# Edge-network layers of the next block moved behind degree products and mixing in TensorE's step of the edge pass

### What is the reference?

```python
h = silu(edge_attr @ fc_w1 / sqrt(8))          # 100000 x 64
h = silu(h @ fc_w2 / sqrt(64))
w = h @ fc_w3 / sqrt(64)                       # 100000 x 256, then scaled by edge_sh
deg = segment_sum(ones, src)                   # the degree products
# mixing branch on the nodes (Q, K, V made earlier)
msg = einsum(Q, KV, Z) * L;  msg = layernorm(msg @ Wm)
h2 = relu(concat([x, msg]) @ W1) @ W2;  out = x + layernorm(h2)
```

### What does the change do?

In TensorE's program of the edge pass, `prep` moves from between `weights` and `degrees` to the end of the step, behind `mix.pe`. No instruction is added or removed, no buffer changes, and the programs of the other engines stay as they are.

```diff
                     for d in range(DUOS):
                         if not last or d + AHEAD < DUOS:
                             weights(*duo_ahead(b, j, d))
+                        degrees(b, j, d)
+                        mix.pe(pe, b, j, d, pre=(up_silu, (b if last else b + 1) * 4 + 3), **mixing)
                         if not last and 1 <= d < 6:
                             prep(b + 1, 1 - j, d - 1)
-                        degrees(b, j, d)
-                        mix.pe(pe, b, j, d, pre=(up_silu, (b if last else b + 1) * 4 + 3), **mixing)
```

### What does the profiler show before the change?

The page is one execution under the profiler, slowest core; times in us unless marked ns, Lnnn a source line. Parts: engine busy times, 40 slices in busy tenths (PEclk is TensorE's granted clock), DMA queues, the critical chain, the costliest instruction groups (busy, mean ns, idle before and its releaser), DMA issues. The chain is left out here.

```text
span 3386.7 us, 57809 instructions
## 1 busy us (share of the span) xinstructions
PE 2832.7 (84%) x11573; PEld 1666.1 (49%) x11627; DVE 2223.6 (66%) x6386; ACT 1816.9 (54%) x4317; POOL 2019.2 (60%) x1957
## 2 busy tenths in 40 slices
PE   1888788888888988879888888898887865899997
PEld 0776455555555555543333333333333754566564
DVE  3999556555555555559898888889887774223222
ACT  6444455555455455547777777777776233222322
POOL 4443576677677676757777777777776125322221
PEclk9999789899899898989999999999999755899998
DMA  7444233333333333346665656566667232221310
GB/s 183 149 153 155 87 125 117 111 115 115 113 112 117 117 117 110 117 134 202 195 200 192 193 191 197 194 201 200 195 199 162 69 122 99 76 68 61 105 60 9
DMA packets 239407, 460.31 MB, mean 136 GB/s; under 512 B 54390, under 2 KB 153994, under 8 KB 239096
## 3 DMA queue, kind: packets, MB, share of 16 engines
q0 software_dynamic: 88240, 239.90, 21.8%
q1 hardware_dynamic: 149510, 218.82, 20.3%
q10 hardware_dynamic: 1600, 0.92, 0.1%
HBM read 291.03 MB, written 175.17 MB: 138 GB/s over the span
## 5 line engine op out<-in xcount | busy, mean ns | idle before, releaser
L1164 PE MATMUL s_pO<-s_msg,s_eq 128*128 128x512 f32 x1664 | 906.5, 627 | 150.6 <-DVE s_msg L1135 102.1
L1041 POOL DMA_INDIRECT s_y<-ytab,s_w x832 | 870.6, 1046 | 264.7 <-issue 232.8
L784 POOL DMA_INDIRECT rec<-e_rec,e_place x784 | 787.7, 1005 | 329.2 <-issue 203.4
L1086 ACT COPY sums<-s_pO x832 | 481.8, 579 | 280.8 <-PE s_pO L1164 265.1
L1164 PEld LDWEIGHTS s_pO<-s_msg,s_eq 128*128 128x128 f32 x1664 | 295.5, 194 | 545.8 <-issue 531.8
L873 DVE TENSOR_SCALAR e_rec<-e_pW,e_shb 128x128 f32<-128x128 f32 x392 | 136.2, 347 | 360.5 <-PE e_pW L941 358.9
L818 ACT ACTIVATE e_rec<-e_pW,e_shb 128x128 f32<-128x128 f32 x392 | 143.8, 367 | 367.2 <-PE e_pW L941 364.5
L1125 DVE TENSOR_TENSOR s_ev<-s_y,s_w 128x384 f32<-128x384 f32 x416 | 229.6, 552 | 149.9 <-DMA s_y<-ytab,s_w 134.3
L1160 PE MATMUL s_pO<-s_zero_b 128*128 128x512 bf16 x780 | 301.6, 387 | 0.0
L941 PE MATMUL e_pW<-e_fc,e_h 64*128 64x256 f32 x1568 | 299.0, 461 | 2.7 <-issue 2.7
L1067 ACT ACTIVATE s_eq<-iota,s_w 128x128 f32<-128x128 f32 x832 | 288.2, 396 | 9.8 <-DMA s_w<-rec 9.8
(11 more groups left out here) (310 smaller groups left out, 5144.4 us busy)
## 6 DMA issues: line engine op xcount, KB each, us to landing
s_w<-rec SPq DMA_DIRECT2D x208, 528.0 KB
s_y<-ytab,s_w POOLq DMA_INDIRECT x832
rec<-n_zer SPq DMA_DIRECT2D x99, 132.0 KB, 1.7
rec<-e_rec,e_place POOLq DMA_INDIRECT x784
buf<-e_zeros SPq DMA_DIRECT2D x48, 172.0 KB
x_w<-in_L_ffn_w SPq DMA_DIRECT2D x16, 512.0 KB, 5.2
x_w<-in_L_ffn_w SPq DMA_DIRECT2D x8, 1024.0 KB, 7.3
x_xb<-buf SPq DMA_DIRECT2D x8, 952.0 KB
```

Of the source, the lines that this page charges most:

```text
L784: pool.indirect_dma_start(k.rec, bass.IndirectOffsetOnAxis(ap=place[:, j, g:g + 1], axis=0), rec[:, j, g, :], None).then_inc(sent[j].sem, 16)
L1041: pool.indirect_dma_start(y[:, s_, :], None, k.ytab, bass.IndirectOffsetOnAxis(ap=w[:, c_, q, D + 1:D + 2].bitcast(I32), axis=0)).then_inc ...
L1086: nc.scalar.copy(k.sums[:, bass.ds(to, CNT)], pO[:, bass.ds(at, CNT)]).then_inc(kept.sem, 1)
L1164: nc.tensor.matmul(pO[:, bass.ds(at[q], CNT)], eq[:, m % 4, g % 2, :], msg[:, m % 4, g % 2, 0:8, :].rearrange("p a c -> p (a c)"), start=F ...
```

### How fast was the old version?

| | us |
|---|---|
| time, median of 3 (lowest to highest) | 3410.31 (3391.86 to 3425.38) |
| profiled execution, its own time | 3388.47 |
| its span | 3386.7 |
| TensorE busy | 2832.7 (84%) |
| VectorE busy | 2223.6 (66%) |
| GpSimd busy | 2019.2 (60%) |
| ScalarE busy | 1816.9 (54%) |

### Did it help?

Change in run time: -1.5%.

| | before | after |
|---|---|---|
| time, median of 4 (lowest to highest), us | 3414.84 (3391.86 to 3425.38) | 3363.83 (3354.99 to 3365.68) |
| profiled execution's span, us | 3386.7 | 3360.3 |
| edge pass, GpSimd's first store to its last, us | 1100.4 | 1051.0 |
| TensorE busy in it, us | 965.5 | 952.9 |
| TensorE idle in it, us | 134.9 | 98.1 |

The ratio is 0.9845, with a 95% interval of 0.9811 to 0.9878: 51 us faster by the medians. The edge pass of the profiled executions is 49.4 us shorter.

What follows compares the result with a forecast made beforehand. The prediction took TensorE's order, with the SiLU's latency, to pace the edge pass. It summed 43 us from even blocks and 12 us from the clock to a 55 us gain, expecting 3355 us, range 3310 to 3402 us.

Steps and rivals of the forecast that it cites:

- That TensorE paces the pass, with the SiLU's latency in it.: Edge pass: TensorE's order, with the SiLU's latency, paces it; TensorE's savings reach GpSimd's stores until those run without gaps.
- 1.8 us net for an even block, nothing for an odd one, 43 us.: Step 5's SiLU wait: even blocks fill it with degree products and hidden layer, odd gain nothing; 24 pairs give 43 us.
- that cost of 0.7 us: Even block: step 3's prep pieces come some 2 us later, so ScalarE's chain starts about 0.7 us later.
- 12 us from a higher clock.: Products behind step 5's long wait ran at half rate; a shorter wait may keep the clock up, adding 12 us.
- well under the 5 us per pair of blocks that GpSimd's gaps allow.: Edge pass: the 55 us total gain stays well below GpSimd's gaps, taken as 5 us per pair of blocks.
- The rival, 1.5 us more a block from a new wait in step 4.: Step 4 has no mixing to hide the first-layer SiLU; 1.5 us more a block, 3441 us; no chance of its own.
- 55 us: Whole edge pass: forecast gain, 43 us from even blocks' step 5 plus 12 us from the clock.

### Why was the prediction right in its total and wrong in some of its steps?

The main cause: before the change TensorE's order set the pace of the edge pass. In step 5 of each even block it stood 2.81 us for a SiLU that comes behind a square root and two table loads on ScalarE, while a hidden layer of 2 us that needed nothing of it was queued behind. The change puts the hidden layer first, and 0.77 us of the wait remain. With only step 5's piece of the next block's network moved, the edge pass fell from 1100.4 to 1046.7 us and the time to 0.9825 of before; the whole change gave 1051.0 us and 0.9845, which is 3363.83 us. What ended the gain was GpSimd, whose stores run without waiting after the change. The prediction was 3355 us, in 3310 to 3402.

**That TensorE paces the pass, with the SiLU's latency in it.** Right. VectorE makes one-hot tiles for the degree products by comparisons, and GpSimd's stores are longer beside them. With these comparisons left out of the kernel before, the stores took 30 us less and the edge pass only 4.3 us less.

**1.8 us net for an even block, nothing for an odd one, 43 us.** Near for the even block, by two misses against each other. I took 2.4 us for the degree products and the hidden layer, and they filled 2.04 us (1013.41 to 1015.45 us); the wait fell by as much, 50 us over 24.5 pairs. And I took 0.7 us off because ScalarE's row of table load, square root, table load and SiLU would start later. It does not: its first load starts 1.79 us after step 4's third-layer products in both kernels. Before:

```profile
1000.67 0.70 PE L941 MATMUL e_pW<-e_fc,e_h 64*128 64x256 f32 x4
...
1002.46 1.28 ACT L1348 ACT_TABLE_LOAD   x1
```

and after, with ScalarE's row up to the SiLU:

```profile
1010.97 0.70 PE L941 MATMUL e_pW<-e_fc,e_h 64*128 64x256 f32 x4
...
1012.76 1.28 ACT L1348 ACT_TABLE_LOAD   x1
...
1014.05 0.20 ACT L1348 ACTIVATE m_sd<-m_ve 128x1 f32<-128x1 f32 x1
...
1014.27 1.28 ACT L798 ACT_TABLE_LOAD   x1
...
1015.57 0.60 ACT L798 ACTIVATE e_h<-e_pH 128x512 f32<-128x512 f32 x1
```

The Trainium skill, page "ScalarE: Activation LUTs", section "What ACT_TABLE_LOAD costs", has about 1283 ns for a load and a drain of about 1380 ns with it. The load agrees with the trace at 1.28 us. Of the drain nothing is seen here, and the trace decides: the square root starts 0.01 us behind its load, and from the start of the first load to that of the SiLU it is 2.81 us.

For the odd block "nothing" was wrong: its wait in step 5 grew from 2.03 to 3.1 us on average. That comes of GpSimd's pace, as is told below.

**Moving the pieces of steps 1 to 4.** I had them only as that cost of 0.7 us, and they are a gain by themselves. With those four moved and step 5 left as it was, the edge pass was 21.5 us shorter than before, 1078.9 us. Some 10 us of that are the first-layer products, 275 ns instead of 288 each behind the mixing; the odd block lost its wait of 0.54 us in step 4, partly given back in step 5. In the whole change none of it shows, as the pass then runs at GpSimd's pace.

**12 us from a higher clock.** Wrong for the change: the granted clock of the edge pass is 0.91 before and after. TensorE's busy time did fall by 12.6 us, but some 10 us of that are the shorter first-layer products. The half-rate stretches moved. Before, the clock was down behind the long wait of the even block (0.52 from 1005.9 to 1012.5 us) and for a time in most odd ones (0.60 from 1031.4 to 1040 us); after, the even block keeps the full clock (1.00 from 1016.2 to 1023 us), and it is down behind the odd block's wait. Before, 450 to 1400 us:

```profile
L941 PE MATMUL e_pW<-e_fc,e_h 64*128 64x256 f32 x1336 | 253.6, 459 | 2.7 <-issue 2.7
...
L1232 PE MATMUL m_pP<-m_x,w 128*128 128x256 f32 x332 | 109.3, 459 | 0.0
```

and after:

```profile
L941 PE MATMUL e_pW<-e_fc,e_h 64*128 64x256 f32 x1416 | 279.7, 475 | 1.3 <-issue 1.1
...
L1232 PE MATMUL m_pP<-m_x,w 128*128 128x256 f32 x362 | 100.6, 400 | 0.2 <-ACT m_hid L1345 0.2
```

The first half of the hidden layer's products went from 459 to 400 ns, the third-layer ones from 459 to 475 ns. Where the odd block's wait grew less, the clock did rise: it was 0.95 with only step 5's piece moved (TensorE's busy time 28 us less than before), and 0.95 with the whole change and VectorE's comparisons left out. Why it stayed at 0.91 in the change itself was not taken apart further.

**"well under the 5 us per pair of blocks that GpSimd's gaps allow."** This step failed, and it hid the most. GpSimd's 784 stores need their busy time and 0.30 us of issue each, 235 us. Before, that was 786.8 + 235 of 1100.4 us, so the gaps were 78 us, 3.2 us per pair, not 5. I had counted all of its waiting for records as gap, though 0.3 us of each such wait is issue. And 14 us of the 78 are issue gaps that no faster TensorE closes: before, from 450 to 1400 us, it was

```profile
POOL rec L784 <- issue: 175.4, 538, 2.1
```

which is 14 us more than 538 times 0.30, and after the change 14 us of gaps are left. So 64 us of waiting could be had, 2.6 us per pair, and the change took all of it. Of that 15.4 us went back, because the stores themselves got longer, 802.2 us instead of 786.8: those beside VectorE's second comparison took 1.46 us on average, where it was 1.28. 64 less 15 is the 49 us by which the pass is shorter.

That the changed pass runs on GpSimd is shown by leaving out VectorE's comparisons: it shortened the stores by 46 us and the changed edge pass by 44.5 us, to 1006.5 us, and the same edit of the kernel before gave 4.3 us. With GpSimd slowed instead, by a clear of a small tile in each step, the changed pass and the unchanged one took 1354.1 and 1350.4 us. So the change is worth 49 us here, 90 us (1096.1 less 1006.5) where the comparisons don't hold GpSimd up, and nothing where GpSimd is slow enough.

**The rival, 1.5 us more a block from a new wait in step 4.** It did not come: on even blocks no wait of TensorE over 0.1 us appears in step 4, and on odd ones the one of 0.54 us is gone.

A wait that grew belongs to the same account. Once GpSimd is last, VectorE waits for landed stores (100.3 us), its variances reach ScalarE late (ScalarE waited 22.6 us for them), and TensorE's wait in the odd block grows to as much as 5.4 us. That is how the slack on TensorE shows when another engine sets the pace, and not a cost of the order of its products: without the comparisons the same wait is at most 2.1 us.

That the total came so near, 55 us against 51, is luck. The 55 us were a sum of TensorE's terms, and what was measured is GpSimd's limit, which the prediction had nearly twice as far off as it was (5 us per pair against 2.6). How the 75 us of the two halves would add without GpSimd's limit was not measured for each half by itself.

### What carries over to other kernels?

In a program that an engine works in order, work that needs nothing from another engine goes ahead of the instruction that waits for one. Look first at the longest single wait: here one of five moved pieces gave the whole gain by itself. Before adding up gains, work out each other engine's floor as its busy time plus its issue time per instruction, and take only what lies above it as headroom; and ask whether its instructions get longer when they are packed closer, as GpSimd's stores did here by 15 us. And read a grown wait on an engine that has stopped being last as slack; a gain in such a place needs the engine that is last to be relieved first.

### What did the runs show of the hardware?

A store of GpSimd took 0.96 us by itself (the median), and up to 2.0 us beside one of VectorE's two comparisons. VectorE and GpSimd in the kernel after, on the timeline:

```profile
1039.25 1.22 DVE L866 TENSOR_TENSOR e_node<-e_iota_b,e_keyb 128x1024 bf16<-128x1024 bf16 x1
1039.32 1.98 POOL L784 DMA_INDIRECT rec<-e_rec,e_place  x1 [0.30 <-issue]
1040.38 0.56 DVE L866 TENSOR_TENSOR e_bin<-e_iota_b,e_keyb 128x392 bf16<-128x392 bf16 x1
```

The store that was under way when the second comparison (eight rows of 49 elements) began ended 0.92 us after that beginning. Between 440 and 1400 us 74 stores were over 0.06 us under way when it began, and every one ended 0.90 to 0.92 us after it. In all 89 stores overlapped that comparison, 1.46 us on average, and 44 of the 47 us by which the stores of that stretch exceed 0.96 us are theirs. The 72 stores that overlapped only the first comparison (eight rows of 128) took 0.96 us. The Trainium skill, page "GPSIMD Engine Reference", section "Key points", says that GpSimd shares its SBUF interfaces with VectorE, with contention from instructions in a two-port mode or with two SBUF inputs. The second comparison agrees with that at 1.46 us; the first, which has two SBUF inputs too, does not at 0.96 us. Why the two differ was not tried.

A clear of 128x96 that is 0.19 us of busy time, with a wait of GpSimd for the clear's own semaphore ahead of the next store, cost 0.8 us between two indirect stores. Most of it is the gap behind the clear (0.82 to 0.91 us, where two stores in a row have 0.30); how much of that the semaphore has was not tried.
